# A graph layer on one core: the scalars' last residual and one of two late node tiles are moved

## What was changed

In `finish` GpSimd's program is gone. ScalarE writes the scaled and shifted scalars into z (one instruction for each batch, `scale_scalars`, two batches ahead), without x. TensorE adds x while it turns the scalars: for component 0 it runs two accumulating matmuls against the identity, of z and of x, in place of one transpose. Of the late tiles, 23 is taken up earlier: its `linear` stands behind the last step's work of group 195, into the bank `hid_ps`, its `take` beside it, and its nine `contract` parts on VectorE between the last two `add_nodes`. Tile 24 is handled as before. The condition for the fast path also asks that tile 23 is complete before group 194 starts.

```diff
             distance = sb("distance", [P, sz.edge_tiles])
             first_f = sb("first_f", [P, G])
             order = sb("order", [P, G])
-            complete = sb("complete", [P, sz.early])
+            complete = sb("complete", [P, sz.early + 1])
             first_i = sb("first_i", [P, BANKS, G], I32)
             strip_lane = sb("strip_lane", [P, 1])
             past = sb("past", [P, 1])
...
                 nc.vector.tensor_tensor(order[:, 1:G], first_f[:, 1:G], first_f[:, 0:G - 1], ALU.subtract)
                 nc.vector.scalar_tensor_tensor(
-                    out=complete[:, :], in0=lane_row[:, 0:sz.early], scalar=float(-2 * P),
+                    out=complete[:, sz.early:], in0=lane_row[:, sz.early:sz.early + 1], scalar=float(-2 * P),
+                    in1=first_f[:, G - 2:G - 1], op0=ALU.mult, op1=ALU.add)
+                nc.vector.scalar_tensor_tensor(
+                    out=complete[:, 0:sz.early], in0=lane_row[:, 0:sz.early], scalar=float(-2 * P),
                     in1=first_f[:, SLOTS * sz.node_from - 1:SLOTS * (sz.node_from + sz.early) - 1:SLOTS],
                     op0=ALU.mult, op1=ALU.add).then_inc(dve_step, 1)
                 dve.wait_ge(dve_step, 4)
...
         hid_ps = ps("hid_ps", [P, 4 * P])
         tile_ps = ps("tile_ps", [P, J, P])
         tpw_ps = [ps(f"tpw_ps{b}", [P, 2, J, C]) for b in range(BANKS)]
-        late_ps = [tpw_ps[s][:, :, :, :].rearrange("p k j c -> p (k j c)").rearrange("p (j n) -> p j n", j=J)
-                   for s in range(2)]
+        late_ps = {sz.early: hid_ps[:, :].rearrange("p (j n) -> p j n", j=J),
+                   sz.early + 1: tpw_ps[0][:, :, :, :].rearrange("p k j c -> p (k j c)").rearrange(
+                       "p (j n) -> p j n", j=J)}
         sum_ps = ps("sum_ps", [P, 512])
         strip_ps = sum_ps[:, 0:F].rearrange("p (j c) -> p j c", j=J)
         node_ps = sum_ps[:, F:F + 2 * REACH].rearrange("p (b n) -> p b n", b=2)
...
                     node.linear(pe, k, 0, tile_ps)
                 if k is not None and u == SLOTS - 1:
                     node.back(pe, k, 0, tile_ps)
+                if static and g == G - 1:
+                    pe.wait_ge(added, G - 2)
+                    node.linear(pe, sz.early, 1, late_ps[sz.early])
             with path.fast(pe):
                 layer1(0, 0)
...
                 layer3(0, 0)
                 run_steps(pe, step, sz, 2)
                 pe.wait_ge(added, G)
-                for k in range(sz.early, sz.tiles):
-                    pe.wait_ge(node.o_squared, k - 1)
-                    node.linear(pe, k, k % 2, late_ps[k % 2])
-                for k in range(sz.early, sz.tiles):
-                    node.back(pe, k, k % 2, late_ps[k % 2])
+                node.linear(pe, sz.early + 1, 0, late_ps[sz.early + 1])
+                node.back(pe, sz.early, 1, late_ps[sz.early])
+                node.back(pe, sz.early + 1, 0, late_ps[sz.early + 1])
         @block.scalar
         def _(act):
...
                     node.take(act, k, 0, tile_ps, k)
                 if k is not None and u == SLOTS - 1:
                     node.give(act, k, 0, tile_ps)
+                if static and g == G - 1:
+                    node.take(act, sz.early, 1, late_ps[sz.early], 0)
             with path.fast(act):
                 silu(0, 0, 0)
                 silu(1, 0, 0)
                 silu(2, 0, 0)
                 run_steps(act, step, sz, 1)
-                for k in range(sz.early, sz.tiles):
-                    node.take(act, k, k % 2, late_ps[k % 2], k - 1)
-                for k in range(sz.early, sz.tiles):
-                    node.give(act, k, k % 2, late_ps[k % 2])
+                node.take(act, sz.early + 1, 0, late_ps[sz.early + 1], sz.early)
+                node.give(act, sz.early, 1, late_ps[sz.early])
+                node.give(act, sz.early + 1, 0, late_ps[sz.early + 1])
         @block.vector
         def _(dve):
...
                 ni, nu = slot_of(i, u, 1)
                 if not (static and g < 2):
                     add_nodes(g - 2)
+                if static and g == G:
+                    for part in range(9):
+                        node.contract(dve, sz.early, 1, acc, part)
                 if k is not None and u == 3:
                     node.contract(dve, k, 0, acc, 8)
                 if here:
...
                 make_hot(0, 0, 0)
                 run_steps(dve, step, sz, 2)
                 node.add_up(dve, sz.early - 1)
-                for k in range(sz.early, sz.tiles):
-                    for part in range(9):
-                        node.contract(dve, k, k % 2, acc, part)
+                for part in range(9):
+                    node.contract(dve, sz.early + 1, 0, acc, part)
                 for k in range(sz.early, sz.tiles):
                     node.add_up(dve, k)
...
         rs_done, nb_done = sem("rs_done"), sem("nb_done")
         moments_cleared = sem("moments_cleared")
         y_done = sem("y_done")
-        scaled, scalars_done = sem("scaled"), sem("scalars_done")
+        scaled = sem("scaled")
         y_out = [sem(f"y_out{s}") for s in range(2)]
         @block.sync
...
             for m, tiles in enumerate(batches):
                 s = m % 2
-                pe.wait_ge(scalars_done, m + 1)
+                pe.wait_ge(scaled, m + 1)
                 pe.wait_ge(z_done, 2 * (m + 1))
                 for q, t in enumerate(tiles):
                     at_least(pe, y_done, t - 2 * Q + 1)
-                    for j in range(J):
+                    nc.tensor.matmul(z_ps[s][q][:, 0, :], z[s][:, q, 0, :], identity[:, :], start=True, stop=False)
+                    nc.tensor.matmul(z_ps[s][q][:, 0, :], x[:, t, 0, :], identity[:, :], start=False, stop=True)
+                    for j in range(1, J):
                         last = nc.tensor.transpose(z_ps[s][q][:, j, :], z[s][:, q, j, :],
                                                    identity[:, :])
                     last.then_inc(z_turned, 1)
...
             act.wait_ge(power_done, 2)
             nc.scalar.activation(root[:, :], power[:, :], ACT.Sqrt, bias=eps_col[:, 0:1]).then_inc(root_done, 1)
+            def scale_scalars(m):
+                tiles, s = batches[m], m % 2
+                at_least(act, z_turned, tiles.start - Q)
+                nc.scalar.activation(z[s][:, 0:len(tiles), 0, :], o[:, 0, tiles.start:tiles.stop, 0, :], ACT.Identity,
+                                     bias=shift[:, 1:2], scale=gain[:, 2:3]).then_inc(scaled, 1)
+            act.wait_ge(gain_step, 4)
+            for m in range(2):
+                scale_scalars(m)
             for m, tiles in enumerate(batches):
                 s, used = m % 2, len(tiles)
                 act.wait_ge(mv_done, 2 * tiles.stop)
                 nc.scalar.activation(sd[s][:, 0:used, :], mv[s][:, 0:used, :, 1], ACT.Sqrt,
                                      bias=eps_col[:, 0:1]).then_inc(sd_done, 1)
+                if m + 2 < len(batches):
+                    scale_scalars(m + 2)
                 act.wait_ge(nb_done, m + 1)
                 at_least(act, y_out[s], 16 * (m // 2))
                 for q in range(used):
...
                                                     z_ps[s][q][:, :, h * C:(h + 1) * C], ACT.Identity,
                                                     bias=nb[s][:, q, h:h + 1], scale=rs[s][:, q, h:h + 1])
                     last.then_inc(y_done, 1)
-
-        @block.gpsimd
-        def _(pool):
-
-            pool.wait_ge(gain_step, 4)
-            for m, tiles in enumerate(batches):
-                s, of = m % 2, slice(tiles.start, tiles.stop)
-                to = z[s][:, 0:len(tiles), 0, :]
-                at_least(pool, z_turned, tiles.start - Q)
-                nc.gpsimd.tensor_scalar(to, o[:, 0, of, 0, :], gain[:, 2:3], shift[:, 1:2], ALU.mult,
-                                        ALU.add).then_inc(scaled, 1)
-                pool.wait_ge(scaled, m + 1)
-                nc.gpsimd.tensor_tensor(to, to, x[:, of, 0, :], ALU.add).then_inc(scalars_done, 1)
         @block.vector
         def _(dve):
```

## What the kernel has to compute

```python
# per edge: gather the sender's projected row, weight it by a small MLP of the edge's
# features, and sum the messages by receiver (msg0, msg1); then per node:
A0 = msg0 @ W_lin0;  A1 = einsum('ncx,cd->ndx', msg1, W_lin1)
vv = sum(A1 * A1, -1)
B0 = Wc0[:, 0]*A0 + Wc0[:, 1]*A0*A0 + Wc0[:, 2]*vv + Wc0[:, 3]*A0**3 + Wc0[:, 4]*A0*vv
B1 = (Wc1[:, 0] + Wc1[:, 1]*A0 + Wc1[:, 2]*A0*A0 + Wc1[:, 3]*vv)[..., None] * A1
o0 = B0 @ WB0 + h0 @ Wsc0;  o1 = einsum('ncx,cd->ndx', B1, WB1) + einsum('ncx,cd->ndx', h1, Wsc1)
n0 = (o0 - mean(o0, 0)) * rsqrt(var(o0, 0) + eps) * gamma0 + beta0
n1 = o1 * (rsqrt(mean(sum(o1*o1, -1)/3, 0) + eps) * gamma1)[None, :, None]
return layernorm(x + concat([n0, n1]))      # over the 256 channels of each node
```

## Where the time went without the edit

| what | value |
| --- | --- |
| time, median of 3 | 2104.28 us (2103.87 to 2105.52) |
| profiled execution | 2110.75 us, its span 2108.4 us |
| busy share over the span | PE 87%, DVE 70%, POOL 72%, ACT 25% |
| from the last `add_nodes` to the last tile's `give` | 2029.22 to 2044.78 us |
| from the first residual to the end | 2052.81 to 2108.4 us |
| span 2062 to 2100 us: busy | DVE 34.1, ACT 21.2, PE 17.5, POOL 11.3 of 38 us; PE clock 0.50 |
| GpSimd in `finish`, per batch of two | L1428 mean 683 ns, L1431 mean 779 ns |
| ScalarE y L1415, 128x256 | mean 564 ns, 50 of them |
| TensorE `back` of tile 23 / of tile 24 | 2036.70 to 2039.19 / 2040.96 to 2044.75 us |

### Profiler output for the unedited kernel

The page is one execution under the profiler, slowest core; times in us unless marked ns, Lnnn a source line. Parts: engine busy times, 40 slices in busy tenths (PEclk is TensorE's granted clock), DMA queues, the critical chain, the costliest instruction groups (busy, mean ns, idle before and its releaser), DMA issues.

```text
span 2108.4 us, 51954 instructions
## 1 busy us (share of the span) xinstructions
PE 1835.3 (87%) x18510; PEld 1018.7 (48%) x18510; DVE 1486.4 (70%) x3613; ACT 524.8 (25%) x1006; POOL 1511.3 (72%) x1598
## 2 busy tenths in 40 slices
PE   5798888888888888888889999999999999989964
PEld 5354444444444444444445555555555555545543
DVE  4477666666666666666667777777777777777758
ACT  2122222222222222222222222222222222222225
POOL 2777777777777777777777777777777777777712
PEclk8699999999999999999999999999999999999985
DMA  8344344444444434444344434444444444344403
GB/s 300 108 117 113 114 113 113 113 114 113 114 113 114 113 113 113 114 113 113 113 115 114 114 113 114 113 113 114 113 113 113 113 115 113 113 113 114 112 21 125
DMA packets 156591, 244.46 MB, mean 116 GB/s; under 512 B 85280, under 2 KB 98208, under 8 KB 156544
## 3 DMA queue, kind: packets, MB, share of 16 engines
q0 software_dynamic: 75024, 204.97, 33.8%
q1 hardware_dynamic: 74912, 32.36, 5.8%
q10 hardware_dynamic: 6608, 6.55, 0.9%
HBM read 230.64 MB, written 13.11 MB: 116 GB/s over the span
## 4 chain that ended last, share of the span: by engine, by line
POOL 65%; issue 24%; PE 4%; DVE 3%; ACT 1%; POOLq 1%; DMA 1%; SPq 0%; DVEq 0%; ACTq 0%
POOL near_X L477 65%; PE near_tpw_ps L516 1%; DMA near_X<-up_rows,idx 1%; PE near_hid_ps L498 1%; PE near_hid_ps L493 1%; PE near_sum_ps L540 1%; DVE fin_z L1467 1%; PE near_hid_ps L503 0%; DVE near_prod L671 0%; PE near_sum_ps L537 0%; DVE fin_bn L1479 0%; DVE fin_z L1465 0%; POOLq L92 0%; DVE fin_mv L1485 0%; PE near_sum_ps L551 0%
## 5 line engine op out<-in xcount | busy, mean ns | idle before, releaser
L477 POOL DMA_INDIRECT near_X<-up_rows,idx x1563 | 1481.0, 948 | 517.8 <-issue 513.3
L671 DVE TENSOR_TENSOR near_prod<-near_tpw_ps,near_X 128x384 f32<-128x384 f32 x1564 | 789.1, 545 | 0.0
L667 DVE TENSOR_TENSOR near_prod<-near_tpw_ps,near_X 128x256 f32<-128x256 f32 x782 | 324.3, 415 | 523.6 <-DMA near_X<-up_rows,idx 488.9
L604 ACT ACTIVATE near_hid<-near_hid_ps 128x512 f32<-128x512 f32 x588 | 351.3, 597 | 1083.7 <-PE near_hid_ps L503 565.3
L516 PE MATMUL near_tpw_ps<-table,near_hid 64*128 64x256 f32 x3136 | 451.7, 407 | 0.0
L537 PE MATMUL near_sum_ps<-near_prod,near_hot 128*24 128x256 f32 x3130 | 251.3, 392 | 193.5 <-DVE sums L681 193.5
L516 PEld LDWEIGHTS near_tpw_ps<-table,near_hid 64*128 64x128 f32 x3136 | 274.1, 189 | 196.1 <-issue 148.1
L540 PE MATMUL near_sum_ps<-near_prod,near_hot 128*24 128x128 f32 x9378 | 339.3, 277 | 0.0
L540 PEld LDWEIGHTS near_sum_ps<-near_prod,near_hot 128*24 128x24 f32 x9378 | 278.7, 105 | 70.0 <-issue 3.1
L537 PEld LDWEIGHTS near_sum_ps<-near_prod,near_hot 128*24 128x24 f32 x3130 | 60.6, 101 | 412.3 <-issue 400.8
L493 PE MATMUL near_hid_ps<-rbf,table 32*128 32x512 f32 x392 | 222.4, 647 | 14.6 <-issue 13.8
(11 more groups left out here) (128 smaller groups left out, 691.0 us busy)
## 6 DMA issues: line engine op xcount, KB each, us to landing
near_X<-up_rows,idx POOLq DMA_INDIRECT x1563
rbf<-rbf_in_dram SPq DMA_DIRECT2D x196, 64.0 KB
x<-x_cm_dram SPq DMA_DIRECT2D x12, 512.0 KB, 13.7
up_rows<-up_sb ACTq DMA_DIRECT2D x12, 512.0 KB, 3.8
out_dram<-fin_y SPq DMA_DIRECT2D x12, 512.0 KB, 2.9
idx<-src_idx_dram SPq DMA_DIRECT2D x196, 4.0 KB
sh<-sh_in_dram SPq DMA_DIRECT2D x196, 16.0 KB
table<-table_dram SPq DMA_DIRECT2D x1, 998.0 KB, 9.2
```

The source lines that it names most:

```text
L477: pool.indirect_dma_start(out=X[u][:, t, :], out_offset=None, in_=up_dram[:, :], in_offset=bass.IndirectOffsetOnAxis(ap=idx[u][:, t:t + 1] ...
L604: nc.scalar.activation(out[:, :], hid_ps[:, :], ACT.Silu).then_inc((act1, act2, act3)[layer], 1)
L667: nc.vector.tensor_tensor(prod[u % 2][:, t, 0::7, :], tpw_ps[b][:, 0:n, 0::3, :], X[u][:, t, 0:C].unsqueeze(2).to_broadcast([P, n, 2, C]), ...
L671: done = nc.vector.tensor_tensor(prod[u % 2][:, t, 1 + 3 * v:4 + 3 * v, :], tpw_ps[b][:, 0:n, 1 + v:2 + v, :].to_broadcast([P, n, 3, C]), ...
```

## Forecast, written ahead of the run

The gather loop fills most of the span unchanged; in the tail one chain sets the end, through VectorE in the finish. 2104.3 - 5.5 (finish) - 2.5 (late tiles) = 2096.3 us, range 2093.3 to 2099.8 us.

## On the chip

The edit hardly moved the run time (-0.27%).

Over 16 runs each, the changed kernel takes 2100.37 us (median; 2096.95 to 2103.08) and the kernel before 2105.46 us (2103.87 to 2107.27). The ratio is 0.9973, 95% interval 0.9966 to 0.998: about 5.7 us faster by the ratio (2105.46 x 0.0027), while the two medians lie 5.1 us apart.

What follows compares the result with a forecast made beforehand.

Steps and rivals of the forecast that it cites:

- about 0.65 us a batch: Finish, VectorE's residual: without GpSimd beside it about 1.1 us instead of 1.77 us, gaining about 0.65 us in eight batches.
- eight such batches and four smaller ones: Finish: eight batches gain about 0.65 us each and four others gain less, together 5.5 us.
- The 5.5 us forecast for the finish: Finish: total gain from VectorE's residual no longer working beside GpSimd, 5.5 us over all batches.
- ScalarE's extra pass: Finish: ScalarE's added pass over the scalars takes about half a microsecond and fits its wait between root and y.
- TensorE's longer turn: Finish: 14 instructions a batch instead of 8, 1.94 us becoming about 3.2 us at half clock, fitting a 3.45 us batch.
- price of 1.45 us for the six instructions: Finish, slower case (chance 0.03): TensorE's turn does not fit; 1.45 us less 0.65 us lands on 11 batches, 2110.6 us.
- the first batch gains nothing: Finish, first batch: no gain, since it no longer waits for GpSimd but its TensorE turn is longer.
- the late tiles give 2.5 us: Late tiles: about 1.7 us from moving tile 23 earlier plus some 0.8 us from a higher clock, 2.5 us.
- The 4.27 us of VectorE's work: Late tiles: tile 23's 4.27 us on VectorE run beside the last group's sums instead of in a row with tile 24's.
- tile 23's linear step: Late tiles: still on TensorE's path, it delays the last two sums by 2.06 us.
- The last sum waits: Late tiles: VectorE makes the last sum wait about 0.5 us.
- The 0.8 us for a higher clock in the last back step: Late tiles: some 0.8 us more gained if the last back step meets a higher clock for part of it.

## Review

### Why the prediction was right in direction and too large

The kernel became about 5.7 us faster (ratio 0.9973) where 8.0 us were forecast. The main cause, shown: in the finish VectorE's residual no longer works beside GpSimd. It takes 1.14 us in a middle batch where it took 1.77 us, so a batch takes 3.46 us where it took 4.11 us, and the finish as a whole 50.6 us where it took 55.6 us. With GpSimd made to do its two old operations again, into a tile nobody reads, the finish went back to 54.2 us although no engine waited for GpSimd; with the matmuls that add x left out, so TensorE back at 8 instructions a batch and at the lower clock, and GpSimd idle, a batch stayed at 3.46 us.

How the two get in each other's way shows in the kernel before. Timeline of one batch there:

```profile
2078.73 0.56 POOL L1428 TENSOR_SCALAR fin_z<-sums,fin_gain,fin_shift 128x256 f32<-128x256 f32 x1 [2.70 <-PE fin_z_ps L1385]
...
2078.92 0.64 DVE L1465 SCALAR_TENSOR_TENSOR fin_z<-sums,fin_gain,x 128x256 f32<-128x256 f32 x1
...
2079.37 0.77 POOL L1431 TENSOR_TENSOR fin_z<-fin_z,x 128x256 f32<-128x256 f32 x1
2079.48 1.21 DVE L1467 SCALAR_TENSOR_TENSOR fin_z<-sums,fin_gain,x 128x512 f32<-128x512 f32 x1
```

VectorE's 256-element instruction ends 0.27 us after GpSimd's first (2079.29), its 512-element one 0.55 us after GpSimd's second (2080.14). Undisturbed they take 0.48 and 0.74 us, so 256 elements more cost about 0.26 us: what is left after GpSimd ends is the time for all of VectorE's elements. By these rows VectorE did not share, it stood still until GpSimd was done. The Trainium skill, page "SBUF — State Buffer", section "SBUF: two separate sides", says of a VectorE operation with two SBUF inputs and a GpSimd operation that reads SBUF, which use one pair of ports of SBUF (the on-chip memory) in common, that whichever "starts first gets the pair for the whole instruction; the other fully blocks". These rows agree, and so does a batch with GpSimd's old operations put back, in which VectorE came first and GpSimd's first operation stretched from 0.56 to 1.11 us. One limit shows in the kernel before: a VectorE instruction with two SBUF inputs that started only 0.09 us behind a GpSimd operation (2074.71 and 2074.62) was done in 0.18 us, before GpSimd ended, so the recorded start of a GpSimd operation is not yet the moment from which it blocks.

Point by point:

- That GpSimd is off the chain but slows VectorE's residual, and that about 0.65 us a batch would come back: right. 4.11 - 3.46 = 0.65 us. The count of eight such batches and four smaller ones was loose: from one batch's root to the next, seven batches gained 0.64 to 0.70 us and three gained 0.2 to 0.5 us. The price was put on the residual alone, but GpSimd also held up the small instruction ahead of it that makes the offsets `fin_nb`: ahead of batch 3's residual, taken as the undisturbed one, this took 0.66 us instead of 0.16. The 5.5 us forecast for the finish became 5.3 us with only the finish changed, and 5.0 us in the trace of the whole change, where 0.35 us were lost in one pause of VectorE that the trace puts down to nothing.
- That ScalarE's extra pass takes about half a microsecond and fits into its wait between root and y: right, 0.58 us there.
- That TensorE's longer turn would take 3.2 us at the lower clock and fit: it fits, but the clock was not foreseen. It was granted in full and the turn took 1.86 us. (By the prediction's own price of 1.45 us for the six instructions the 3.2 should have been 3.4; with GpSimd's old operations put back one turn did run at the lower clock, in 3.33 us, and its batch still took 3.45 us.) Either way a middle batch, whose chain runs through VectorE, was not made longer.
- That the first batch gains nothing: right, and for the reason given. From the first residual to the first root it takes 5.64 us where it took 5.46 us: TensorE starts 1.29 us behind the first residual instead of 2.33 us, but its turn is longer. Without the matmuls that add x this stretch took 4.40 us, so here the six instructions cost 1.24 us.
- That the late tiles give 2.5 us: this is the step that was mis-sized. They gave 1.3 us, in the whole change and with only the late tile changed (1.25 us); of the 1.2 us that is missing, 0.8 us is the clock of the next point and 0.4 us the balance of what follows. The 4.27 us of VectorE's work did leave the end. Against them stand 1.8 us of tile 23's linear step (predicted 2.06). The last sum waits 0.85 us, not 0.5: TensorE was done at 2029.85, and before the change the sum began 0.13 us behind TensorE, but now it starts at 2030.83, 0.98 us behind, as VectorE's program still had 0.52 us of tile 23's polynomial and then 0.46 us of loading the sum's address ahead of it. And VectorE starts tile 24 0.49 us behind ScalarE's copy where tile 23 had followed in 0.11 us, a loss of 0.4 us that was not foreseen; it stands in all four traces with this late code, which put it down to nothing, so its cause stays open. 4.27 - 1.8 - 0.85 - 0.4 = 1.2 us.
- The 0.8 us for a higher clock in the last back step: not there. It took 3.8 us (2038.69 to 2042.47) as before. In one of the four traces with the same late code it ran at the upper clock and took 2.0 us, so this term hung on something that neither the prediction nor the traces settle.

So the sum of 8 us became 1.3 + 5.0 = 6.3 us between the two traces, and about 5.7 us (4.2 to 7.2 by the interval) in the timed runs. The absolute time, forecast as 2096.3 us from a base of 2104.28 us, came out as 2100.37 us beside 2105.46 us, 0.6 us above the upper end of the forecast range (2099.8 us). Of the 4.1 us between forecast and result 1.2 us is the base, which lies higher over more runs; the rest is the gain, which was forecast too large.

### What to carry to other kernels

An engine off the chain can still set the length of the chain: look for an instruction on the critical engine whose duration differs between stretches with and without GpSimd at work, and price the change by that difference. When work is put between two steps of another chain on the same engine, count what stands behind it in program order, register loads included, not only its arithmetic. Where a program puts its work on the engine with free time (here ScalarE in its wait between root and y, TensorE a batch ahead), six instructions more for every eight need not show; in the first batch, where the chain does wait for TensorE's turn, they cost 1.24 us.

### What the runs showed of the hardware

- TensorE's granted clock differed in the finish without any effect on the time of a middle batch: 1.00 with 14 instructions a batch, 0.50 with the 8 of the kernel in which x is not added, 3.46 us both times. With 14 instructions and GpSimd kept busy the clock fell for a stretch (mean 0.88 over 28 us), so the number of instructions alone does not settle it.
- The same late code ran its last back step in 3.8 us in three traces and in 2.0 us in one. Timeline of the kernel in which x is not added:

```profile
2035.65 0.49 PE L1299 MATMUL near_tpw_ps<-x,table 128*128 128x128 f32 x2 [3.68 <-DVE node_b L1293]
2035.97 0.39 PE L1300 MATMUL near_tpw_ps<-node_b,table 128*128 128x128 f32 x2
2036.20 0.81 PE L1301 MATMUL near_tpw_ps<-x,table 128*128 128x384 f32 x2
2036.85 0.81 PE L1302 MATMUL near_tpw_ps<-node_b,table 128*128 128x384 f32 x2
```

  In the kernel after, the same step stood behind the same idle time of 3.68 us and ran at half that speed. These 1.8 us may be a part of the 6 us by which the changed kernel's runs spread, but only one of these runs was traced; the traces do not show what decides the clock here.
- The gather loop, the same in all six programs, took 1952.4 to 1956.3 us from the start of its first gather to the start of its last (for example 53.4 to 2005.8 us with only the finish changed, 54.2 to 2010.5 us in the kernel before). That scatter is three times the late tile's gain, which is why the trace's own intervals had to size it.
